# Graph attention over chunks of edges: from a loop over turns to straight code, with the Relu part kept in PSUM

**Profiler page.** The page is one execution under the profiler, slowest core; times in us unless marked ns, Lnnn a source line. Parts: engine busy times, 40 slices in busy tenths (PEclk is TensorE's granted clock), DMA queues, the critical chain, the costliest instruction groups (busy, mean ns, idle before and its releaser), DMA issues. The chain is left out here.

```text
span 5008.4 us, 104691 instructions
## 1 busy us (share of the span) xinstructions
PE 3858.0 (77%) x35615; PEld 3682.5 (74%) x35615; DVE 2749.1 (55%) x9696; ACT 1966.5 (39%) x5304; POOL 1771.5 (35%) x1743
## 2 busy tenths in 40 slices
PE   2999999997999979999656666666666666666666
PEld 2899999996999969999546666666665656666664
DVE  5899999997000020000446666666666666666666
ACT  3444444444000020000225555555555555555553
POOL 3111101100000000000037766767766767767670
PEclk7999999998999989999768888888888888888887
DMA  4333333334677737777232222222222222222221
GB/s 143 149 154 142 160 144 151 160 134 181 253 283 282 283 161 283 283 283 283 78 88 73 70 70 71 70 67 72 70 68 71 71 68 71 71 68 70 69 67 54
DMA packets 185308, 674.64 MB, mean 135 GB/s; under 512 B 49600, under 2 KB 133429, under 8 KB 166226
## 3 DMA queue, kind: packets, MB, share of 16 engines
q1 hardware_dynamic: 124978, 549.73, 28.7%
q0 software_dynamic: 55984, 120.52, 10.4%
q10 hardware_dynamic: 4080, 0.54, 0.1%
HBM read 503.56 MB, written 167.08 MB: 134 GB/s over the span
## 5 line engine op out<-in xcount | busy, mean ns | idle before, releaser
L625 POOL DMA_INDIRECT arena<-att_rows,idx_all x1612 | 1609.3, 998 | 772.7 <-issue 453.7
L673 PE MATMUL bank<-arena 128*128 128x128 f32 (+1 forms) x14406 | 1769.1, 278 | 5.1 <-PEq L596 5.1
L673 PEld LDWEIGHTS bank<-arena 128*128 128x128 f32 x14406 | 1671.7, 192 | 5.6 <-issue 5.6
L1724 PE MATMUL bank<-work,arena 128*128 128x128 f32 x3224 | 570.3, 332 | 826.0 <-DVE mid L1547 783.8
L1724 PEld LDWEIGHTS bank<-work,arena 128*128 128x128 f32 x3224 | 491.1, 233 | 851.9 <-ACT work L1634 430.0
L656 DVE BATCH_NORM_STATS2 stats<-mid 128x6 f32<-128x128 f32 (+1 forms) x147 | 42.6, 290 | 1111.5 <-ACT mid L715 1111.5
L968 ACT COPY arena<-bank 128x392 f32<-128x392 f32 x782 | 379.6, 486 | 634.5 <-PE bank L898 633.6
L898 PE MATMUL bank<-work 128*128 128x98 bf16 x9375 | 523.1, 208 | 96.3 <-DVE work L744 70.4
L898 PEld LDWEIGHTS bank<-work 128*128 128x128 bf16 x9375 | 477.3, 98 | 122.8 <-DVE work L744 87.5
L744 DVE TENSOR_TENSOR work<-work,scratch 128x1568 bf16<-128x1568 bf16 x588 | 536.9, 968 | 0.0
L1354 POOL MEMSET mid<- 128x6282 f32 x1 | 5.3, 5333 | 1424.4 <-POOLq L596 1424.4
(11 more groups left out here) (216 smaller groups left out, 5192.5 us busy)
## 6 DMA issues: line engine op xcount, KB each, us to landing
arena<-adjacency SPq DMA_DIRECT2D x98, 3136.0 KB, 10.3
adjacency<-arena SPq DMA_DIRECT2D x49, 3136.0 KB, 9.7
scratch<-in_edge_attr SPq DMA_DIRECT2D x402, 128.0 KB, 2.1
arena<-att_rows,idx_all POOLq DMA_INDIRECT x1612, 2.5
att_rows<-work SPq DMA_DIRECT2D x25, 128.9 KB
work<-in_x SPq DMA_DIRECT2D x25, 125.0 KB
x_rows<-work SPq DMA_DIRECT2D x25, 125.0 KB
work<-x_rows SPq DMA_DIRECT2D x25, 125.0 KB
```

The source lines that it names most:

```text
L625: pool.indirect_dma_start(out=out_rows[:, j, 0:width], out_offset=None, in_=table, in_offset=bass.IndirectOffsetOnAxis(ap=chunk_idx[:, j:j ...
L673: ins = nc.tensor.matmul(agg_bank[b % 2][:, 0:n], h_nodes[:, i, :], source[:, i, 0:n], start=(i == 0), stop=False)
L1724: ins = nc.tensor.matmul(bank[4 + d][:, 0:P], rows[:, u, j, 0:P], prob_turned[:, d, j * P:(j + 1) * P], start=(j == 0), stop=(j == J - 1))
```

**Old kernel.**

| | before |
|---|---|
| median of 3 runs | 5017.05 us |
| profiled execution, its time and its span | 5010.53 us, 5008.4 us |
| granted TensorE clock, mean | 0.898 |
| TensorE busy | 3858.0 us (77%) |
| VectorE busy | 2749.1 us (55%) |
| ScalarE busy | 1966.5 us (39%) |
| GpSimd busy | 1771.5 us (35%) |
| instruction queue q8 | 205 packets, 3.36 MB |

**Task.**

```python
h = (node_features @ W_node.T).reshape(num_nodes, H, HD)
e = (edge_features @ W_edge.T).reshape(num_edges, H, HD)
att = jnp.sum(jnp.concatenate([h[src], h[tgt], e], axis=-1) * a, axis=-1)
att = jnp.where(att > 0, att, 0.2 * att)
m = jnp.maximum(jax.ops.segment_max(att, tgt, num_segments=num_nodes), 0.0)
ex = jnp.exp(att - m[tgt])
denom = segment_sum(ex, tgt) + (num_edges - deg)[:, None] * jnp.exp(-m)
h_prime = segment_sum((ex / denom[tgt])[:, :, None] * h[src], tgt)
x = _layernorm(x + h_prime.reshape(num_nodes, H * HD), axis=-1)
```

**Modification.**

`chunks` becomes `unrolled`: VectorE, ScalarE, TensorE and the queue of the edge loads run all 403 chunks as straight code, with constants for addresses and waits. VectorE loads one base per chunk, as a stage of lag 0 ahead of the maximum, without the bounds check at run time; the bases are held at 0 or above when they are computed. The Relu part is written over the scores in their PSUM bank, and the maximum reads it there; TensorE's next transpose into that bank waits for the maximum instead of the Relu.

```diff
-        def chunks(eng, stages, load_bases=None):
...
-            with eng.Fori(1, TURNS) as i:
-                base = load_bases(i * SLOTS - LOOK, SLOTS + LOOK) if load_bases else None
-                for u in range(SLOTS):
-                    for f, lag in stages:
-                        run(f, i * SLOTS + (u - lag), u - lag, i if u >= lag else i - 1, base)
...
+        def unrolled(stages):
+            for i in range(CH + max(lag for _, lag in stages)):
                 for f, lag in stages:
+                    c = i - lag
+                    if 0 <= c < CH:
+                        f(c, c % SLOTS, c // SLOTS)
...
-                nc.vector.tensor_scalar(bs[:, 0:GRP], spread[:, 0:GRP], float(N - 1), None, ALU.min).then_inc(s_bases, 1)
+                nc.vector.tensor_scalar(bs[:, 0:GRP], spread[:, 0:GRP], float(N - 1), 0.0, ALU.min,
+                                        ALU.max).then_inc(s_bases, 1)
...
-        def load_bases(start, n):
+        def load_base(c):
             return nc.values_load_multi_w_load_instructions(
-                base_int[0:1, bass.ds(start, n)], engines=[mybir.EngineType.DVE], min_val=0, max_val=N - 1)[1]
+                base_int[0:1, c:c + 1], engines=[mybir.EngineType.DVE], min_val=0, max_val=N - 1,
+                skip_runtime_bounds_check_because="the chip clamps a chunk's first node to 0 and N - 1")[1][0]
...
-                            nc.vector.tensor_tensor_reduce(out=score[:, d, :], in0=score[:, d, :], in1=rise[:, d, :],
+                            nc.vector.tensor_tensor_reduce(out=score[:, d, :], in0=score[:, d, :], in1=bank[d][:, :],
...
+                            def fetch_base(c, u, turn):
+                                base[c] = load_base(c)
+                            unrolled([
...
+                                (lambda c, u, t: own_parts(c, c, u, dst_rel[:, c, :], base[c], landed_at(t), c + 1), 1),
+                                (lambda c, u, t: diagonals(c, u), 3),
+                                (lambda c, u, t: mask(c, u), 1),
+                                (fetch_base, 0),
+                                (lambda c, u, t: maximum(c, u), 2)])
...
-                            nc.scalar.activation(rise[:, d, :], bank[d][:, :], ACT.Relu, bias=tgt_part[:, d, 1:2],
+                            nc.scalar.activation(bank[d][:, :], bank[d][:, :], ACT.Relu, bias=tgt_part[:, d, 1:2],
                                                  scale=0.8 * MASK).then_inc(lrelued, 1)
...
-                                after(pe, lrelued, q - 1)
+                                after(pe, maxed, q - 1)
```

More of the change, by code:

```diff
@@ L34 @@
 SLOTS = 8
-LOOK = 5
 TILE = 125
@@ L56, in gnn_program @@
     CH = -(-E // CHUNK)
-    TURNS = (CH - 1) // SLOTS
     GRP = -(-CH // P)
@@ L171, in after @@
                 eng.wait_ge(s, n)
-        def chunks(eng, stages, load_bases=None):
-            def run(f, c, k, turn, base):
-                f(c, k % SLOTS, turn, *([base[k + LOOK]] if load_bases else []))
-            base = [None] * LOOK + list(load_bases(0, SLOTS)) if load_bases else None
-            for u in range(SLOTS):
-                for f, lag in stages:
-                    if u >= lag:
-                        run(f, u - lag, u - lag, 0, base)
-            with eng.Fori(1, TURNS) as i:
-                base = load_bases(i * SLOTS - LOOK, SLOTS + LOOK) if load_bases else None
-                for u in range(SLOTS):
-                    for f, lag in stages:
-                        run(f, i * SLOTS + (u - lag), u - lag, i if u >= lag else i - 1, base)
[L191 to L196, removed]
+        def unrolled(stages):
+            for i in range(CH + max(lag for _, lag in stages)):
+                for f, lag in stages:
+                    c = i - lag
+                    if 0 <= c < CH:
+                        f(c, c % SLOTS, c // SLOTS)
         run_buf = cut(0, 2, CHUNK, of=scratch)
@@ L1372, in gnn_program @@
         score = cut(1024, 2, CHUNK)
-        rise = cut(2048, 2, CHUNK)
         prob = cut(3072, 2, CHUNK)
@@ L1430, in _ @@
                         with sp.If(wide < 1):
[L1431 to L1436, removed]
+                            for c in range(CH - 1):
+                                u = c % SLOTS
                                 sp.wait_ge(ea_turned, c + 1)
-                                sp.dma_start(ea_slot[:, c % SLOTS, :], per_chunk[:, c, :]).then_inc(ea_landed[c % SLOTS], 16)
+                                sp.dma_start(ea_slot[:, u, :], per_chunk[:, c, :]).then_inc(ea_landed[u], 16)
                             sp.wait_ge(ea_turned, CH)
@@ L1571, in _ @@
                         with dve.If(wide < 1):
[L1572 to L1581, removed]
+                            base = [None] * CH
+                            def fetch_base(c, u, turn):
+                                base[c] = load_base(c)
+                            unrolled([
+                                (lambda c, u, t: compare_tops(c, u, base[c]), 4),
+                                (lambda c, u, t: negate(c, u), 3),
+                                (lambda c, u, t: scale_parts(c, u, base[c]), 5),
+                                (lambda c, u, t: raise_top(c, u, base[c]), 4),
+                                (lambda c, u, t: merge(c, base[c]), 5),
+                                (lambda c, u, t: own_parts(c, c, u, dst_rel[:, c, :], base[c], landed_at(t), c + 1), 1),
[3 more added lines that the diff above has]
+                                (lambda c, u, t: maximum(c, u), 2)])
                         with dve.Else():
@@ L1658, in _ @@
                         with act.If(wide < 1):
-                            chunks(act, [
+                            unrolled([
                                 (lambda c, u, t: save_score(c, u), 1),
@@ L1749, in _ @@
                             pe.sem_inc(ea_turned, SLOTS)
-                            chunks(pe, [(lambda c, u, t: sum_up(c, u), 4),
+                            unrolled([(lambda c, u, t: sum_up(c, u), 4),
                                         (lambda c, u, t: turn_probs(c, u), 3),
```

**After the run.** The kernel now needs 4.6% less time.

| | before | after |
|---|---|---|
| median | 5016.12 us (4 runs) | 4779.92 us (4 runs, 4772.36 to 4813.49) |
| ratio after / before | | 0.9544, 95% interval 0.9498 to 0.9589 |
| profiled execution, its time and its span | 5010.53, 5008.4 us | 4779.94, 4777.2 us |
| VectorE's running-top subtraction, first to last start | 2603.5 to 4917.3 us | 2599.6 to 4684.5 us |
| granted TensorE clock, mean over the span | 0.898 | 0.885 |

The kernel is 236 us faster. The attention, timed by the running-top subtraction (L1535 before, L1515 after), went from 2313.8 to 2084.9 us, so the gain is there: 229 us of the 231 by which the two spans differ. Per step (402 steps from chunk to chunk) that is 5.756 and 5.186 us.

What follows compares the result with a forecast made beforehand. VectorE's loop-head stops and GpSimd's gathers were taken to bound the attention; without the stops, the chain's 5.24 us per chunk gives 197 us, with fewer clock drops 215, from 5016.12 to 4802 us, 8 in 10 between 4755 and 4890.

Steps and rivals of the forecast that it cites:

- The stop at VectorE's loop head: VectorE, once per turn of 8 chunks: stops 6.7 to 6.8 us, 50 times, about 337 us; other engines run dry.
- The Relu kept in PSUM: Relu part of the attention: writing it into PSUM was claimed to change little.
- TensorE's new wait for the maximum: TensorE in the attention: this wait was claimed to end before the running-top update that TensorE waits for anyway.
- What the stop is made of: VectorE's loop head: 13 base loads and the branch, 6.74/13 = 0.52 us a load.
- The load hides once it is spread: VectorE, one load per chunk ahead of the maximum: most of its cost hides in the 0.77 us idle for ScalarE.
- How much of the stops is kept: Whole attention: of about 337 us of stops, 197 us gained by pace, say 215 with fewer clock drops.
- the slower of two paces: Attention, per chunk: the TensorE, VectorE and ScalarE chain at 5.24 us against GpSimd at 5.12; the slower limits.
- The pace term: Attention, 403 chunks: 403 x (5.73 - 5.24) = 197 us gained.
- The guess for the clock: Attention chain: fewer clock drops without the stops bring it nearer GpSimd's 5.12 us, raising the gain from 197 to 215.
- the choice of the turn: Chain pace between loop heads, read from two chunks, 3514.05 to 3524.52 us: 5.24 us per chunk.
- The fear of late instructions: Straight streams arriving late or load not hiding: 82 us lost, time about 5100 us; chance of slower 0.05.

**Why the prediction was right, and where its sizes were off.**

The prediction was 4802 us, a gain of about 215; 236 were measured.

**The stop at VectorE's loop head is the cause: right.** The prediction held that VectorE's stop once per turn of eight chunks, 6.74 us, keeps the other engines waiting. In the trace before, one load of 13 bases and 13 bounds tests fill that stop. With VectorE alone in straight code, and every other engine still in its loop, the kernel took 4767.8 us; the whole change took 4779.9, and the kernel before 5016. The Relu kept in PSUM, alone, made no difference (5009.97 us, ratio 0.9994, 0.9984 to 1.0003), as forecast, and TensorE's new wait for the maximum appears nowhere in the waits. In straight code the Relu put back into SBUF gave 4788.7 us against 4779.9, which the intervals do not separate.

**What the stop is made of: mis-sized.** The prediction put 13 loads and a branch into 6.74 us, 0.52 us a load. The trace has one load of 13 registers at 2.95 us, or 0.23 us a register, and 13 bounds tests that the prediction did not see; with the tests left out of the loop the stop was 3.14 us, so they cost 3.60. The branch adds next to nothing: the load starts 0.55 us after the last maximum ahead of it does, while that still runs. Of such stops there were 49 and not 50; the last head has 8 loads and stopped 3.82 us. "Runtime: NRT & Kernel Launch" in the Trainium skill (section on instruction fetch mechanics) gives about 200 ns per register for the register loads that the runtime adds to a program. The 0.23 us per register in the loop are near it, but one register alone took 0.304 us, and the first load of 8, ahead of the pipeline, 0.63 us in all; why that one was so short stays open. The same section says that a taken branch out of the fetched code stalls for a new fetch; VectorE's heads show no such stall within their stop.

**The load hides once it is spread: right.** With even the bounds test put back into the straight code, 0.21 us of instructions per chunk or 83 us in all, the kernel took 4769.9 us. The place is right, but it is not the wait for ScalarE that hides them: load and test run beside the masking ahead of that wait (3501.5 to 3502.1 us, the masking until 3502.24).

**How much of the stops is kept: right in kind, with a wrong reason.** The prediction took the slower of two paces: the chain of TensorE, ScalarE and VectorE at 5.24 us per chunk, GpSimd at 5.12. The chain is the limit: with three gathers of four the kernel took 4781.8 us, and GpSimd merely waited 634.8 us for slots. The two paces are close, as the prediction had them: after the change GpSimd's gathers and pauses are 5.13 us per chunk (1519.1 + 471.2 us over 388 chunks), its wait for slots fell from 242.8 to 11.2 us, and with the Relu back in SBUF it was GpSimd, at 5.25, that set the pace. But the 5.24 was read in one turn, and the turns of before were of two kinds. The windows of two neighbouring turns of before, then of two stretches after (busy us and count of PE, PEld, DVE, ACT, POOL, then the granted clock as a share of 2.4 GHz, DMA share, GB/s):

```profile
3510.00:3547.00 37.00, 28.96 (x182) 27.81 (x182) 25.47 (x134) 21.04 (x61) 26.99 (x28) 0.81 0.29 75
3556.00:3592.00 36.00, 24.95 (x192) 23.97 (x193) 28.21 (x150) 23.73 (x67) 23.84 (x24) 0.92 0.27 68
```

```profile
3300.00:3330.00 30.00, 23.94 (x156) 22.84 (x156) 21.29 (x111) 18.20 (x54) 22.87 (x24) 0.83 0.32 80
3330.00:3365.00 35.00, 29.55 (x151) 28.39 (x152) 22.59 (x115) 18.53 (x53) 26.77 (x28) 0.62 0.30 73
```

TensorE's sum-up of a chunk, eight matmuls, in the turn at 0.92, and after the change in the stretch at 0.62:

```profile
3558.84 2.05 PE L1724 MATMUL bank<-work,arena 128*128 128x128 f32 x8 [8.28 <-DVE mid L1547]
3564.47 1.13 PE L1724 MATMUL bank<-work,arena 128*128 128x128 f32 x8 [0.96 <-DVE mid L1547]
3569.09 1.13 PE L1724 MATMUL bank<-work,arena 128*128 128x128 f32 x8 [1.43 <-DVE mid L1547]
3573.26 1.13 PE L1724 MATMUL bank<-work,arena 128*128 128x128 f32 x8 [0.97 <-DVE mid L1547]
```

```profile
3341.18 1.20 PE L1710 MATMUL bank<-work,arena 128*128 128x128 f32 x8 [1.49 <-DVE mid L1527]
...
3346.94 2.08 PE L1710 MATMUL bank<-work,arena 128*128 128x128 f32 x8 [0.75 <-ACT work L1620]
...
3353.58 2.08 PE L1710 MATMUL bank<-work,arena 128*128 128x128 f32 x8 [0.75 <-ACT work L1620]
```

The sum-up takes 1.13 us at the high level of the clock (granted 1.00, 2.4 GHz) and 2.05 to 2.08 at the low one (0.50, 1.2 GHz). In the fast turn the first sum-up after the stop, with TensorE 8.28 us idle, is slow and all others are fast, and the steps, after a first one of 5.5, are 4.16 to 4.77 us. In the other turn slow and fast ones alternate, and steps of 4.8 and 5.6 us with them. Both kinds come behind the same stop, so the short steps are not a catching-up after it. Straight code has no turns of the fast kind that hold for long: its steps go in pairs around 5.13 us, or five in a row at 6.64 us where the clock stays low. Taken from sum-up to sum-up, one step of a pair has the high level throughout (4.72 us from 3305.78 us, granted 1.00), and in the other the clock falls to 0.50 (5.51 us from 3300.27 us, at 0.50 from 3302 to 3304). The prediction hoped for fewer clock drops without the stops. The clock went the other way: 0.85 in the attention before (2650 to 4850 us), 0.82 after (2650 to 4620 us).

So the sum is: 49 steps with a head went from 11.58 to 5.19 us, which is 313 us; 353 steps without one went from 4.95 to 5.19 us, which takes 84 back; 229 remain. With only the bounds tests left out of the loop the same was given back: 176 us off the stops, 83 off the time, with steps without a head at 5.20 and the clock in the attention at 0.81. Executions of the same kernel go with the clock too: the kernel after took 4772.4 us at a mean of 0.887 and 4813.5 at 0.866. That GpSimd is not what takes it back was shown; that the clock is, is argued from these rows side by side, since no run held the clock still.

The forecast's 215 us were 197 for the pace, 5.73 - 5.24 us per chunk, and 18 guessed for fewer clock drops. The pace term was too small: 5.76 - 5.19 were measured, 229 us. The guess for the clock brought the sum nearer for a reason that did not hold, which was luck. So was the choice of the turn: in the fast kind steps are 4.16 to 4.77 us, and the sum would have gone by GpSimd's 5.12.

**The fear of late instructions: nearly empty.** The instruction queues moved 6.36 MB instead of 3.86. The waits on "issue" that came new, 50.5 us of ScalarE ahead of one copy and 6.5 us of VectorE ahead of the maximum, are short (1.7 us at the longest), and with only VectorE straight the time is the same within the intervals.

**What to carry to other kernels.**

Register loads and their bounds tests in one place at the head of a loop stopped the engine for their sum (13 registers and 13 tests, 6.6 of 6.74 us), while the same work, one per step beside a longer instruction of the engine, cost nothing. Ask of a loop head what its engine does there before blaming the branch, and write out the engine that stops; the others could stay in their loops here. Do not credit a removed stop in full: read the steps between the stops over several turns, as they need not stay as short once the stops are gone.

**What was not expected of the hardware.**

The operands of a VectorE instruction change the length of GpSimd's gathers. Rows of before, VectorE with both operands in SBUF beside the gathers of GpSimd:

```profile
3499.42 0.68 DVE L1498 TENSOR_TENSOR work<-scratch,z 128x512 f32<-128x512 f32 x1
3499.47 1.44 POOL L625 DMA_INDIRECT arena<-att_rows,idx_all  x1 [0.30 <-issue]
3500.87 0.69 DVE L1509 CUSTOM_DVE_ANT_0 work<-work 128x512 f32<-128x512 f32 x1 [0.77 <-ACT work L1617]
3501.22 1.16 POOL L625 DMA_INDIRECT arena<-att_rows,idx_all  x1 [0.30 <-issue]
3502.68 0.94 POOL L625 DMA_INDIRECT arena<-att_rows,idx_all  x1 [0.30 <-issue]
```

And of after, where the maximum reads one operand from PSUM:

```profile
3503.21 0.69 DVE L1489 CUSTOM_DVE_ANT_0 work<-work,bank 128x512 f32<-128x512 f32 x1 [0.30 <-ACT bank L1603]
3503.43 0.94 POOL L609 DMA_INDIRECT arena<-att_rows,idx_all  x1 [0.30 <-issue]
```

A gather alone takes 0.94 us. One that began beside the masking (L1498) took 1.44, one beside the maximum from SBUF (L1509) 1.16; beside the maximum from PSUM (L1489) it took 0.94. In the whole attention before, 27 gathers began within the first 0.3 us of a maximum and took 1.35 us on average, none under 1.21; with the PSUM edit alone 31 did, and all took 0.94 or 0.95. The mean of all gathers fell with it from 998 to 981 ns. "SBUF — State Buffer" in the Trainium skill (section "SBUF: two separate sides") says that a VectorE instruction with two SBUF inputs and a GpSimd instruction that reads SBUF block each other fully on a shared port pair. For the gathers these rows agree (1.44 and 1.16 us against 0.94); a blocked VectorE they do not show, its masking took 0.68 us beside the gather. In the loop the shorter gathers were worth no time (5009.97 us against 5012.25). In straight code they took the pace from GpSimd, 5.25 us per chunk with the Relu in SBUF and 5.13 with it in PSUM, but the chain is hardly faster: 4788.7 and 4779.9 us, not apart by their intervals.

The clock was the other surprise: a kernel with fewer stops was granted less of it (0.82 against 0.85 in the attention), and one loop gave fast and slow turns in alternation.
